# An attention and expert block on one core: other PSUM banks for some projections, combine weights and rotary pieces at other steps, and the last group's transposes on TensorE

## The chip, the cores and the metric

The kernel runs on one core of one Trainium2 chip. The metric is the time of one execution in microseconds on the device. The kernel before has a median of 499.74 us.

## The reference

With xn the layer norm of x (2 sequences of 1024 tokens, 128 features), the block returns x + attention(xn) + experts(xn), all in float32. The attention is:

```python
q = jnp.einsum('bsd,qd->bsq', x, wq)            # 16 heads of 64
kv_latent = jnp.einsum('bsd,ld->bsl', x, w_kv_down)   # 64 wide
k = jnp.einsum('bsl,ql->bsq', kv_latent, w_k_up)
v = jnp.einsum('bsl,ql->bsq', kv_latent, w_v_up)
q = q * cos + _rotate_half(q) * sin
k = k * cos + _rotate_half(k) * sin
scores = jnp.einsum('bhsd,bhtd->bhst', q, k) / jnp.sqrt(jnp.float32(D)) + causal
probs = jax.nn.softmax(scores, axis=-1)
out = jnp.einsum('bsq,dq->bsd', probs @ v, wo)
```

The experts are 16 SiLU networks (128 to 64 to 128) of which each token takes four, chosen through two of four groups and weighted by sigmoid scores, and one shared network 256 wide.

## The kernel before, in words

The program is written by hand for each engine, with semaphores; nothing reorders it. The names of the semaphores and lines are those of the code below.

The start (L311 to L413) is the layer norm, the weights' transposes, the latent rows (64 numbers for each token, `lat`), the routing on VectorE, and the shared expert in four blocks of 512 tokens. At the end of it the combine weights are transposed (L401), copied by ScalarE (L600), written to DRAM by SP (L265) and read back spread over partitions (L260).

The experts run in two passes (`PASSES`) of 16 steps: an up product (L495), SiLU on ScalarE (L610), a multiply by the spread combine weights on VectorE (L823, the gate, counted by `gated`), and two steps later the down product (L512). Between them stand eleven early rotary pieces (`early_pieces`): a piece is 256 tokens of q or k projected for a quad of heads (L375 for q, L377 and L378 for k), turned by VectorE (L703). The other 53 pieces come in the main loop, turned by ScalarE's copy and GpSimd.

The main loop works in `GRPS` = 64 groups. Group k is a pair of heads (rows a = 0 and 1) and two query blocks of 128 tokens, a long one (8, 7, 6 or 5 blocks of keys) and a short one (1, 2, 3 or 4), nine together. The short one's width goes by k % 4. In iteration k TensorE does, in this order:

- the short scores of group k + 1 (L428, PSUM banks 4 and 5, at most 512 wide) and the long ones (banks 0 to 3),
- the projection of group k - 4 (L482, banks 4 and 5), which multiplies the finished product by `mix` (value and output weights folded together),
- the products of group k - 3 (L469, bank 6): 18 matmuls of the latent rows with the transposed probabilities,
- one rotary piece (bank 7), up to k = 52.

VectorE takes the row maxima and adds the mask (L801, short ones first), transposes the group's probabilities in 32x32 blocks (L814, one half after the short maxima, one after the long) and takes reciprocals (L808). ScalarE takes the exponentials (L633), scales the projection of group k - 4 by the reciprocals (L626, `scaled`) between the short and the long ones, and copies the products of group k - 3 (L616, `oT`) between the two long ones. All its copies have line L538. GpSimd adds the scaled projection to `acc` (L888). SP sends each group's 32x32 blocks to their place in four transfers (L248, `exchange`), in all 256, and the stacks of turned q and k (L277). For that exchange the latent rows are kept in another order of tokens (`latp`, L252).

After group 63's scores TensorE has four rounds of projection and products left, then the last projection, its scaling, its add and the store (L304).

Each float32 matmul leaves two records in the trace, each transpose one.

## Time and profile before

| | us |
|---|---|
| median of 3 runs (499.51 to 504.91) | 499.74 |
| the profiled execution | 499.52 |
| its span, first to last instruction | 497.3 |
| TensorE matmuls busy | 458.0 (92%) |
| VectorE busy | 414.6 (83%) |
| ScalarE busy | 364.4 (73%) |
| GpSimd busy | 308.4 (62%) |

The engine names in the rows are PE (TensorE's matmuls), PEld (its weight loads), DVE (VectorE), ACT (ScalarE), POOL (GpSimd) and SPq (SyncE's queue of transfers). PEclk is the clock that TensorE was granted, as a share of 2.4 GHz. A shape such as 128x256 is partitions by elements. The ends of matmuls are modelled.

### The profile page before, as it was taken

How to read it: one execution, taken by the hardware profiler on the slowest of the kernel's cores; microseconds unless marked ns; L12 is line 12 of the kernel's file. 1: busy time of each engine (PE TensorE's matmuls, PEld its weight loads, DVE VectorE, ACT ScalarE, POOL GpSimd, SP SyncE). 2: the span in 40 equal slices, each digit the busy share in tenths (PEclk: the TensorE clock that was granted, in tenths of full speed). 3: DMA queues.
4: the chain of work that ended last, by engine and by line, in shares of the span. 5: the costliest groups of instructions: out<-in, count | busy, mean ns of one | idle time of the engine just before them, and what ended most of it. 6: DMA issues, size and time to landing. Idle time of an engine off the chain costs nothing.

```text
span 497.3 us, 12275 instructions
## 1 busy us (share of the span) xinstructions
PE 458.0 (92%) x4356; PEld 333.8 (67%) x4356; DVE 414.6 (83%) x863; ACT 364.4 (73%) x960; POOL 308.4 (62%) x257
## 2 busy tenths in 40 slices
PE   2898999997699999999999999999999999999875
PEld 2666777764376776777676767776777777666664
DVE  5693756648999999999999999998999999999950
ACT  2664132236698888889888889898888889888862
POOL 1013602300778889888988988898889888522242
PEclk9999899999899999999999999999999999999997
DMA  9712653700888889888888988888999989899883
GB/s 263 214 37 71 197 165 129 277 21 3 211 260 247 257 246 273 245 237 255 256 255 244 246 247 258 236 242 250 273 270 262 264 250 259 259 259 260 237 232 99
DMA packets 58877, 109.01 MB, mean 219 GB/s; under 512 B 10161, under 2 KB 17473, under 8 KB 58689
## 3 DMA queue, kind: packets, MB, share of 16 engines
q1 hardware_dynamic: 56256, 106.78, 74.7%
q10 hardware_dynamic: 2560, 1.45, 1.0%
q8 instruction: 35, 0.57, 0.4%
q14 instruction: 26, 0.20, 0.1%
HBM read 14.23 MB, written 1.18 MB: 31 GB/s over the span
## 4 chain that ended last, share of the span: by engine, by line
PE 70%; DVE 14%; issue 7%; DMA 4%; SPq 3%; ACT 1%; DVEq 0%; POOLq 0%; POOL 0%; ACTq 0%
PE ps L469 21%; PE ps L428 19%; PE ps L375 6%; DVE zig L814 6%; PE ps L482 5%; PE ps L512 5%; PE ps L495 5%; DVE prob L801 5%; SPq L248 2%; PE ps L377 2%; PE ps L378 1%; DMA acc<-x 1%; PE ps L391 1%; DMA qk<-roped 1%; PE ps L410 1%
## 5 line engine op out<-in xcount | busy, mean ns | idle before, releaser
L633 ACT ACTIVATE prob<-prob,negmax 128x1024 f32<-128x1024 f32 (+7 forms) x256 | 197.4, 772 | 30.3 <-DVE negmax L801 27.3
L801 DVE CUSTOM_DVE_ANT_0 prob<-ps,mask 128x1024 f32<-128x1024 f32 (+7 forms) x256 | 181.7, 746 | 21.4 <-PE ps L428 20.6
L814 DVE STREAM_TRANSPOSE zig<-prob 128x1152 f32<-128x1152 f32 x128 | 175.6, 1373 | 0.2 <-issue 0.2
L870 POOL TENSOR_TENSOR prod<-raw,rope 128x1024 f32<-128x1024 f32 x53 | 125.6, 2370 | 63.0 <-ACT raw L538 32.7
L428 PE MATMUL ps<-qk 64*128 64x512 f32 (+3 forms) x768 | 143.4, 504 | 7.9 <-DVE negmax L801 5.7
L469 PE MATMUL ps<-fastT,latp 128*64 128x128 f32 x2304 | 142.1, 278 | 1.4 <-DMA fastT<-zig 1.4
L469 PEld LDWEIGHTS ps<-fastT,latp 128*64 128x64 f32 x2304 | 126.5, 138 | 10.6 <-DMA fastT<-zig 1.6
L888 POOL TENSOR_TENSOR acc<-acc,scaled 128x256 f32<-128x256 f32 x128 | 93.6, 731 | 50.0 <-ACT scaled L538 45.0
L428 PEld LDWEIGHTS ps<-qk 64*128 64x128 f32 x768 | 66.3, 186 | 65.9 <-issue 47.5
L879 POOL TENSOR_TENSOR roped<-prod 128x512 f32<-128x512 f32 x64 | 84.3, 1316 | 35.1 <-DVE prod L703 30.5
L538 ACT ACTIVATE scaled<-ps,rden 128x128 f32<-128x128 f32 x256 | 73.1, 368 | 22.8 <-PE ps L482 21.5
L482 PEld LDWEIGHTS ps<-mix,oT 64*128 64x128 f32 x512 | 36.8, 187 | 30.5 <-issue 23.2
L610 ACT ACTIVATE hid<-ps 128x512 f32<-128x512 f32 x32 | 19.1, 597 | 46.3 <-PE ps L495 46.3
L482 PE MATMUL ps<-mix,oT 64*128 64x128 f32 x512 | 43.0, 284 | 10.9 <-DVE negmax L801 8.5
L823 DVE TENSOR_TENSOR hid<-hid,spread 128x512 f32<-128x512 f32 x32 | 24.9, 778 | 29.6 <-ACT hid L610 21.9
L633 ACT ACTIVATION_READ_ACCUMULATOR prob<-prob,negmax 128x1 f32 x256 | 49.2, 192 | 0.0
L512 PEld LDWEIGHTS ps<-down,hid 128*128 128x128 f32 x256 | 33.6, 195 | 11.1 <-issue 10.6
L375 PE MATMUL ps<-xT,wqT 128*128 128x256 f32 x128 | 35.8, 402 | 2.0 <-DVE prod L703 2.0
L512 PE MATMUL ps<-down,hid 128*128 128x128 f32 x256 | 34.1, 279 | 0.0
L495 PE MATMUL ps<-xT,up 128*128 128x512 f32 x64 | 33.6, 608 | 0.0
L538 ACT ACTIVATE raw<-ps 128x512 f32<-128x512 f32 x53 | 31.2, 589 | 0.0
L375 PEld LDWEIGHTS ps<-xT,wqT 128*128 128x128 f32 x128 | 22.3, 191 | 12.8 <-issue 7.1
(104 smaller groups left out, 260.7 us busy)
## 6 DMA issues: line engine op xcount, KB each, us to landing
fastT<-zig SPq DMA_DIRECT2D x256, 288.0 KB, 4.7
qk<-roped SPq DMA_DIRECT2D x32, 512.0 KB, 5.5
spread<-comb SPq DMA_DIRECT2D x64, 128.0 KB, 2.9
rope<-c_rope SPq DMA_DIRECT2D x1, 1536.0 KB, 11.1
acc<-x SPq DMA_DIRECT2D x2, 512.0 KB, 5.3
wq_raw<-wq ACTq DMA_DIRECT2D x1, 512.0 KB, 6.3
wo_raw<-wo ACTq DMA_DIRECT2D x1, 512.0 KB, 7.2
down<-e_down SPq DMA_DIRECT2D x1, 512.0 KB, 7.9
```

The costliest lines, as they stand in the source:

```text
L375: last = nc.tensor.matmul(to, wqT[:, w, :], xT[:, tokens], start=True, stop=True)
L428: mm = nc.tensor.matmul(to, qk[p][half, 0, rows], qk[p][half, 1, lo:hi], start=True, stop=True)
L469: last = nc.tensor.matmul(to, latp[:, first + kb, :], fastT[s][:, :, a, at, :], start=(at == 0), stop=(at == QB))
L482: last = nc.tensor.matmul(ps[:, 4 + a, c * P:(c + 1) * P], oT[k % 2][half, c * P:(c + 1) * P], mix[half, m0, :], start=True, stop=True)
L512: last = nc.tensor.matmul(ps[:, 4 + d // ECH, i * P:(i + 1) * P], hid[:, c, i * P:(i + 1) * P], down[:, c, :], start=(c == 0 and i == 0), ...
L538: return nc.scalar.activation(dst, src, ACT.Copy, scale=scale)
L633: nc.scalar.activation(row, row, ACT.Exp, bias=negmax[:, col:col + 1], scale=-1.0, accum_out=den[:, col:col + 1]).then_inc(exp_done, 1)
L801: nc.vector.tensor_tensor_reduce(row_sb(k, r), row_ps(k, r), mask[:, S - width:], -1.0, 3e38, ALU.add, ALU.min, accum_out=negmax[:, col:co ...
L814: nc.vector.transpose(zig[k % ZIGS][:, :, a].rearrange("p c b n -> p b c n"), prob[k % 2][a][:].rearrange("p (b c n) -> p b c n", b=QB + 1 ...
L870: nc.gpsimd.tensor_tensor(prod[:, e % 2], raw[:, e % 2].unsqueeze(2).broadcast_to([P, 2, 2, QW]), turns(e), ALU.mult).then_inc(rope_pool, 1)
L879: nc.gpsimd.tensor_tensor(roped[n % 2][:, z // 4, :, quarter(e)], prod[:, e % 2, 0], prod[:, e % 2, 1], ALU.add).then_inc(rot_done, 1)
L888: nc.gpsimd.tensor_tensor(rows, rows, scaled[k % 2][:, a], ALU.add).then_inc(ad_done, 1)
```

## The change

- The transposes of the combine weights and their copy move from behind the last block of the shared expert to one block earlier, and into bank 7.
- In the first pass the six early rotary pieces stand at steps 3 to 8, not 0 to 5.
- The projection of a group with k % 4 = 2 goes to banks 6 and 7, and the products of a group with k % 4 = 3 to bank 4. The waits follow.
- The last half of the second key stack is sent one exchange earlier.
- The last group (63) is not transposed by VectorE and SP: TensorE transposes its 18 blocks of probabilities, VectorE copies them, and its products use `nat`, latent rows in the natural order of tokens (tiles 8 to 15 are kept so, next to `latp`). It is taken ahead of group 62 (`at_position`). For these two groups VectorE scales and adds from PSUM into `acc`; ScalarE's scaling and GpSimd's adds of them go.
- The columns of maxima and sums have rings of six, not eight.

```diff
...
-RING = 8
+RING = 6
...
-    return [sum(EARLY[:w]) + k] if k < EARLY[w] else []
+    first = 0 if w else 3
+    return [sum(EARLY[:w]) + k - first] if first <= k < first + EARLY[w] else []
...
+def proj_bank(k, a):
+    return (6 if k % 4 == 2 else 4) + a
+def out_bank(k):
+    return 4 if k % 4 == 3 else 6
+def at_position(j):
+    return {GRPS - 2: GRPS - 1, GRPS - 1: GRPS - 2}.get(j, j)
+LAST_BANKS = [0, 1, 2, 3, 7]
...
-                sp.dma_start(latp[bass.ds(c, 32, step=4)], lat[32 * c:32 * c + 32]).then_inc(in_latp, 16)
+                sp.dma_start(latp[bass.ds(c, 32, step=4), 0:QB], lat[32 * c:32 * c + 32]).then_inc(in_latp, 16)
+                sp.dma_start(latp[bass.ds(c, 32, step=4), QB:], nat[32 * c:32 * c + 32]).then_inc(in_latp, 16)
...
-                exchange(k)
+                if k < GRPS - 1:
+                    exchange(k)
...
                     stack_half(n, 1, 0)
-                if k % 8 == 0 and 1 <= unit_of(k) < UNITS:
-                    stack_half(unit_of(k), 1, 1)
+                n = unit_of(k + 1)
+                if (k + 1) % 8 == 0 and 1 <= n < UNITS:
+                    stack_half(n, 1, 1)
                 if k == GRPS // 2 + LAG + 3:
...
-            for k in range(GRPS - 4, GRPS):
-                sp.wait_ge(ad_done, 2 * (k + 1))
+            for j in range(GRPS - 4, GRPS):
+                k = at_position(j)
+                if j < GRPS - 2:
+                    sp.wait_ge(ad_done, 2 * (j + 1))
+                else:
+                    sp.wait_ge(fin_done, 4 * (j - GRPS + 3))
                 lower_i, gap = SHORT[k % 4], LONG[k % 4] - SHORT[k % 4]
...
                 pe.wait_ge(shared_act, 2 * b)
-                if b == BLOCKS:
+                if b == BLOCKS - 1:
...
                     pe.wait_ge(comb_done, 1)
+                    pe.wait_ge(first_dve, 3)
                     for half in range(B):
-                        last = nc.tensor.transpose(ps[:, 5, half * P:(half + 1) * P],
+                        last = nc.tensor.transpose(ps[:, 7, half * P:(half + 1) * P],
                                                    route[:, 1, half * P:(half + 1) * P], ident[:])
...
-                        pe.wait_ge(scaled_done, 4 * (k - LAG - 2))
+                        pe.wait_ge(scaled_done, 4 * (k - LAG - 2 - (k % 4 == 0)))
+                    if k > LAG + 2 and k % 4 == 0:
+                        pe.wait_ge(o_done, k - LAG - 1)
...
-            def products(k):
+            def products(j):
+                k = at_position(j)
...
-                pe.wait_ge(in_fast[s], SWAPS * (k // RING4 + 1))
+                values = latp[:, first:first + QB, :]
+                if k == GRPS - 1:
+                    pe.wait_ge(last_dve, 5)
+                    values = nat
+                else:
+                    pe.wait_ge(in_fast[s], SWAPS * (k // RING4 + 1))
...
-                    pe.wait_ge(in_latp, 64)
+                    pe.wait_ge(in_latp, 128)
...
-                if k:
-                    pe.wait_ge(o_done, k)
+                if j:
+                    pe.wait_ge(o_done, j)
+                if out_bank(j) == 4:
+                    pe.wait_ge(max_done, min(4 * (j + LAG + 1) + 1, 4 * GRPS))
...
-                        to = ps[HD * a:HD * a + HD, 6, (r // 2) * P:(r // 2 + 1) * P]
-                        last = nc.tensor.matmul(to, latp[:, first + kb, :], fastT[s][:, :, a, at, :],
+                        to = ps[HD * a:HD * a + HD, out_bank(j), (r // 2) * P:(r // 2 + 1) * P]
+                        last = nc.tensor.matmul(to, values[:, kb, :], fastT[s][:, :, a, at, :],
...
-            def project(k):
+            def turn_last():
+                k = GRPS - 1
+                pe.wait_ge(max_done, 4 * GRPS)
+                pe.wait_ge(exp_done, 4 * GRPS)
+                for n in range(2 * (QB + 1)):
+                    a, at = n // (QB + 1), n % (QB + 1)
+                    last = nc.tensor.transpose(ps[:, LAST_BANKS[n // 4], n % 4 * P:(n % 4 + 1) * P],
+                                               prob[k % 2][a][:, at * P:(at + 1) * P], ident[:])
+                    if n % 4 == 3 or n == 2 * QB + 1:
+                        last.then_inc(last_pe, 1)
+            def project(j):
+                k = at_position(j)
...
-                pe.wait_ge(o_done, k + 1)
-                if k:
-                    pe.wait_ge(scaled_done, 4 * k)
-                pe.wait_ge(max_done, min(4 * (k + LAG + 2) + 2, 4 * GRPS))
+                pe.wait_ge(o_done, j + 1)
+                if j:
+                    pe.wait_ge(scaled_done, min(4 * j, 4 * (GRPS - 2)))
+                if j == GRPS - 2:
+                    pe.wait_ge(last_dve, 5)
+                if proj_bank(j, 0) == 6:
+                    pe.wait_ge(rope_act, min(j + LAG + 1, PIECES * UNITS - LATER))
+                else:
+                    pe.wait_ge(max_done, min(4 * (j + LAG + 2) + 2, 4 * GRPS))
...
-                        last = nc.tensor.matmul(ps[:, 4 + a, c * P:(c + 1) * P],
-                                                oT[k % 2][half, c * P:(c + 1) * P], mix[half, m0, :],
+                        last = nc.tensor.matmul(ps[:, proj_bank(j, a), c * P:(c + 1) * P],
+                                                oT[j % 2][half, c * P:(c + 1) * P], mix[half, m0, :],
...
+                if k == GRPS - 1:
+                    turn_last()
...
+                    if k > LAG and proj_bank(k - LAG - 1, 1) == 7:
+                        pe.wait_ge(scaled_done, 4 * (k - LAG))
...
-            copied(copy(lat[:].rearrange("p (b i) l -> p b i l", i=4), by_token[:, :, :, 0:LAT]))
+            copy(lat[:].rearrange("p (b i) l -> p b i l", i=4), by_token[:, 0:2, :, 0:LAT])
+            copied(copy(nat[:].rearrange("p (b i) l -> p b i l", i=4), by_token[:, 2:4, :, 0:LAT]))
...
                     nc.scalar.activation(hid_shared[:, b % 2, c, :], ps[:, 5 + c, :], ACT.Silu).then_inc(shared_act, 1)
-                if b == BLOCKS:
+                if b == BLOCKS - 1:
                     act.wait_ge(combT_pe, 1)
-                    copy(combT[:], ps[:, 5, 0:B * P].rearrange("p (h n) -> p h n", h=B)).then_inc(combT_done, 1)
+                    copy(combT[:], ps[:, 7, 0:B * P].rearrange("p (h n) -> p h n", h=B)).then_inc(combT_done, 1)
                 if b:
...
-                copy(oT[k % 2][:], ps[:, 6, 0:2 * P]).then_inc(o_done, 1)
+                copy(oT[k % 2][:], ps[:, out_bank(k), 0:2 * P]).then_inc(o_done, 1)
...
-                if k >= LAG + 1:
+                if LAG + 1 <= k < GRPS + LAG - 1:
...
                     row_max(k + 1, 3)
-                turn_fast(k, 0)
+                if k < GRPS - 1:
+                    turn_fast(k, 0)
                 if k + 1 < GRPS:
...
                     row_max(k + 1, 1)
-                turn_fast(k, 1)
+                if k < GRPS - 1:
+                    turn_fast(k, 1)
                 reciprocals(k)
+            def copy_last(n):
+                k, lo, hi = GRPS - 1, 4 * n, min(4 * n + 4, 2 * (QB + 1))
+                dve.wait_ge(last_pe, n + 1)
+                if n == 0:
+                    dve.wait_ge(pv_done, k - RING4 + 1)
+                to = fastT[k % RING4].rearrange("p q a b n -> p q (a b) n")[:, :, lo:hi].rearrange("p q m n -> p m q n")
+                nc.vector.tensor_copy(to, ps[:, LAST_BANKS[n], 0:(hi - lo) * P].rearrange(
+                    "p (m q n) -> p m q n", q=4, n=32)).then_inc(last_dve, 1)
+            def finish(j):
+                k = at_position(j)
+                lower_i, gap = SHORT[k % 4], LONG[k % 4] - SHORT[k % 4]
+                dve.wait_ge(ad_done, 2 * (k - 3))
+                for a in range(2):
+                    dve.wait_ge(proj_pe, 2 * j + a + 1)
+                    if a:
+                        dve.wait_ge(fin_done, 4 * (j - GRPS + 2) + 2)
+                    for c in range(2):
+                        col = ring_col(k, 2 * c + a)
+                        row = acc[:, unit_of(k) // QUADS * QB + lower_i + (1 - c) * gap, :]
+                        nc.vector.scalar_tensor_tensor(row, ps[:, proj_bank(j, a), c * P:(c + 1) * P],
+                                                       rden[:, col:col + 1], row, ALU.mult, ALU.add).then_inc(fin_done, 1)
+            for n in range(5):
+                copy_last(n)
+            dve.wait_ge(rden_done, GRPS)
+            for j in (GRPS - 2, GRPS - 1):
+                finish(j)
```

**First place: TensorE at the start of the experts.** L495 (L546 in the new program) is an up product, L375 (L398) a query piece, L512 (L563) a down product. Before:

```order
L495 MATMUL ps<-xT,up 128x512 [waits combT_done,first_dve]
L375 MATMUL ps<-xT,wqT 128x256 x2
L495 MATMUL ps<-xT,up 128x512
L375 MATMUL ps<-xT,wqT 128x256 x2
L495 MATMUL ps<-xT,up 128x512
L375 MATMUL ps<-xT,wqT 128x256 [waits rope_dve]
L375 MATMUL ps<-xT,wqT 128x256
L512 MATMUL ps<-down,hid 128x128 [waits added,shared_out_done,gated]
L512 MATMUL ps<-down,hid 128x128 x3
L495 MATMUL ps<-xT,up 128x512
```

Now:

```order
L546 MATMUL ps<-xT,up 128x512 [waits combT_done,first_dve]
L546 MATMUL ps<-xT,up 128x512 x2
L563 MATMUL ps<-down,hid 128x128 [waits added,shared_out_done,gated]
L563 MATMUL ps<-down,hid 128x128 x3
L546 MATMUL ps<-xT,up 128x512
L398 MATMUL ps<-xT,wqT 128x256 x2
L563 MATMUL ps<-down,hid 128x128 [waits gated]
L563 MATMUL ps<-down,hid 128x128 x3
L546 MATMUL ps<-xT,up 128x512 [waits silu_act]
L398 MATMUL ps<-xT,wqT 128x256 x2
```

The first three up products now follow each other, the first down product stands behind them, and the first rotary piece behind the fourth up product.

**Second place: TensorE in an iteration with k % 4 = 2 of the main loop**, from the second long score product on. `oT0` is the finished product, `fastT3` the transposed probabilities. Before:

```order
L428 MATMUL ps<-qk0 128x512 [waits max_done]
L428 MATMUL ps<-qk0 128x512
L428 MATMUL ps<-qk0 128x128 x2
L482 MATMUL ps<-mix,oT0 128x128 [waits max_done,scaled_done,o_done]
L482 MATMUL ps<-mix,oT0 128x128 x3
L469 MATMUL ps<-fastT3,latp 64x128 [waits o_done,in_fast3]
L469 MATMUL ps<-fastT3,latp 64x128 x17
L377 MATMUL ps<-lT,wkT 128x256 [waits rope_act]
L378 MATMUL ps<-lT,wkT 128x256
L377 MATMUL ps<-lT,wkT 128x256
L378 MATMUL ps<-lT,wkT 128x256
L428 MATMUL ps<-qk1 128x128 [waits scaled_done,max_done,in_qk1]
```

Now:

```order
L452 MATMUL ps<-qk0 128x512 [waits max_done]
L452 MATMUL ps<-qk0 128x512
L452 MATMUL ps<-qk0 128x128 x2
L533 MATMUL ps<-mix,oT0 128x128 [waits rope_act,scaled_done,o_done]
L533 MATMUL ps<-mix,oT0 128x128 x3
L503 MATMUL ps<-fastT3,latp 64x128 [waits max_done,o_done,in_fast3]
L503 MATMUL ps<-fastT3,latp 64x128 x17
L400 MATMUL ps<-lT,wkT 128x256 [waits scaled_done,rope_act]
L401 MATMUL ps<-lT,wkT 128x256
L400 MATMUL ps<-lT,wkT 128x256
L401 MATMUL ps<-lT,wkT 128x256
L452 MATMUL ps<-qk1 128x128 [waits scaled_done,o_done,max_done,in_qk1]
```

The instructions are the same; the projection no longer waits for maxima (`max_done`), the products do; the key piece waits for the projection's scaling (`scaled_done`), and the next short scores for ScalarE's copy of these products (`o_done`).

**Third place: TensorE after the last scores**, from the projection of group 59 on; `prob10` and `prob11` are group 63's probabilities. Before:

```order
L482 MATMUL ps<-mix,oT1 128x128 [waits max_done,scaled_done,o_done]
L482 MATMUL ps<-mix,oT1 128x128 x3
L469 MATMUL ps<-fastT0,latp 64x128 [waits o_done,in_fast0]
L469 MATMUL ps<-fastT0,latp 64x128 x17
L482 MATMUL ps<-mix,oT0 128x128 [waits max_done,scaled_done,o_done]
L482 MATMUL ps<-mix,oT0 128x128 x3
L469 MATMUL ps<-fastT1,latp 64x128 [waits o_done,in_fast1]
L469 MATMUL ps<-fastT1,latp 64x128 x17
```

Now:

```order
L533 MATMUL ps<-mix,oT1 128x128 [waits max_done,scaled_done,o_done]
L533 MATMUL ps<-mix,oT1 128x128 x3
L513 MATMUL ps<-ident,prob10 128x128 [waits exp_done,max_done]
L513 MATMUL ps<-ident,prob10 128x128 x8
L513 MATMUL ps<-ident,prob11 128x128 x9
L503 MATMUL ps<-fastT0,latp 64x128 [waits o_done,in_fast0]
L503 MATMUL ps<-fastT0,latp 64x128 x17
```

And now at the end, where `fastT3` with `nat` is group 63 and `fastT2` is group 62:

```order
L503 MATMUL ps<-fastT3,nat 64x128 [waits o_done,last_dve]
L503 MATMUL ps<-fastT3,nat 64x128 x17
L533 MATMUL ps<-mix,oT0 128x128 [waits last_dve,rope_act,scaled_done,o_done]
L533 MATMUL ps<-mix,oT0 128x128 x3
L503 MATMUL ps<-fastT2,latp 64x128 [waits max_done,o_done,in_fast2]
L503 MATMUL ps<-fastT2,latp 64x128 x17
L533 MATMUL ps<-mix,oT1 128x128 [waits max_done,scaled_done,o_done]
L533 MATMUL ps<-mix,oT1 128x128 x3
```

The 18 transposes (L513) stand between the projection of group 59 and the products of group 60. Group 63's products and projection come ahead of group 62's, and wait for VectorE's copies (`last_dve`) in place of the exchange.

## Rows read from the trace of the kernel before

**Rows 1.** Windows: us, busy us of each engine, granted clock, DMA share, GB/s.

```profile
60.00:80.00 20.00, 20.00 (x125) 15.22 (x124) 10.32 (x14) 6.15 (x11) 3.05 (x2) 1.00 0.51 166
...
200.00:250.00 50.00, 49.18 (x524) 36.14 (x520) 46.75 (x99) 44.25 (x122) 43.16 (x36) 1.00 0.88 251
...
400.00:450.00 50.00, 48.05 (x532) 34.75 (x528) 48.93 (x102) 44.05 (x122) 31.34 (x29) 1.00 0.90 259
```

**Rows 2.** Timeline, 38 to 62 us: start, us, engine, line, operation [idle before, releaser].

```profile
40.08 0.60 ACT L597 ACTIVATE hid_shared<-ps 128x512 f32<-128x512 f32 x1 [0.26 <-PE ps L391]
...
42.36 0.38 ACT L538 ACTIVATE combT<-ps 128x256 f32<-128x256 f32 x1
...
43.67 1.02 PE L495 MATMUL ps<-xT,up 128*128 128x512 f32 x2
...
48.16 0.69 DVE L823 TENSOR_TENSOR hid<-hid,spread 128x512 f32<-128x512 f32 x1 [7.59 <-DMA spread<-comb]
...
50.16 1.13 PE L375 MATMUL ps<-xT,wqT 128*128 128x256 f32 x4 [2.02 <-DVE prod L703]
```

**Rows 3.** Windows, columns as in rows 1 (the clock is the third last).

```profile
50.00:56.00 6.00, 5.84 (x24) 4.60 (x25) 4.26 (x7) 0.60 (x1) 4.56 (x3) 0.72 0.60 190
126.00:130.00 4.00, 2.48 (x16) 1.55 (x16) 4.00 (x11) 3.55 (x8) 2.54 (x2) 1.00 0.84 256
```

**Rows 4.** Timeline, 218 to 226 us: an iteration with a key piece, k % 4 = 2.

```profile
219.72 2.21 PE L428 MATMUL ps<-qk 64*128 64x512 f32 x12
...
222.34 0.71 PE L482 MATMUL ps<-mix,oT 64*128 64x128 f32 x8 [0.41 <-DVE negmax L801]
...
225.22 0.39 ACT L538 ACTIVATE oT<-ps 128x256 f32<-128x256 f32 x1
...
225.77 2.21 PE L428 MATMUL ps<-qk 64*128 64x128 f32 x12
```

**Rows 5.** Timeline, TensorE, 242 to 249 us: an iteration with a query piece.

```profile
242.47 2.21 PE L428 MATMUL ps<-qk 64*128 64x512 f32 x12
...
248.91 2.21 PE L428 MATMUL ps<-qk 64*128 64x128 f32 x12
```

**Rows 6.** Waits: who waited for whom, us in total, times, longest.

```profile
PE ps L482 <- DVE negmax L801: 8.5, 19, 0.6
...
PEld ps L428 <- DMA qk<-roped: 1.1, 2, 0.7
```

**Rows 7.** Timeline, 432 to 434 us: an iteration behind the last rotary piece.

```profile
432.40 0.38 ACT L538 ACTIVATE oT<-ps 128x256 f32<-128x256 f32 x1
...
433.41 0.26 DVE L801 CUSTOM_DVE_ANT_0 prob<-ps,mask 128x128 f32<-128x128 f32 x1
```

**Rows 8.** Timeline, 473 to 498 us: the drain.

```profile
476.17 0.19 ACT L633 ACTIVATION_READ_ACCUMULATOR prob<-prob,negmax 128x1 f32 x1
...
476.25 2.19 PE L469 MATMUL ps<-fastT,latp 128*64 128x128 f32 x36
...
478.92 0.72 PE L482 MATMUL ps<-mix,oT 64*128 64x128 f32 x8 [0.48 <-ACT oT L538]
...
484.32 3.76 PE L469 MATMUL ps<-fastT,latp 128*64 128x128 f32 x36 [1.37 <-DMA fastT<-zig]
...
491.87 0.71 PE L482 MATMUL ps<-mix,oT 64*128 64x128 f32 x8 [0.48 <-ACT oT L538]
...
492.70 1.14 ACT L538 ACTIVATE scaled<-ps,rden 128x128 f32<-128x128 f32 x4 [0.88 <-PE ps L482]
...
493.46 1.52 POOL L888 TENSOR_TENSOR acc<-acc,scaled 128x256 f32<-128x256 f32 x2 [1.78 <-ACT scaled L538]
```

**Rows 9.** By line: TensorE's transposes of wq, xn and wo.

```profile
L339 PE MATMUL ps<-ident,xn 128*128 128x128 f32 x16 | 2.6, 286 | 1.1 <-DVE xn L687 1.1
...
L325 PE MATMUL ps<-ident,wq_raw 128*128 128x128 f32 x8 | 2.0, 428 | 0.9 <-DMA wq_raw<-wq 0.9
...
L356 PE MATMUL ps<-ident,wo_raw 128*128 128x128 f32 x8 | 1.0, 272 | 0.0
```

More of the change, by code:

```diff
@@ L109, in block_kernel @@
         latp = sb("latp", [P, TILES, LAT], f32)
+        nat = sb("nat", [P, QB, LAT], f32)
         mix = sb("mix", [P, HEADS // 2, P], f32)
@@ L625, in scale_rows @@
                         col = ring_col(k, 2 * c + a)
-                        copy(scaled[k % 2][:, a, 1 - c, :], ps[:, 4 + a, c * P:(c + 1) * P],
+                        copy(scaled[k % 2][:, a, 1 - c, :], ps[:, proj_bank(k, a), c * P:(c + 1) * P],
                              rden[:, col:col + 1]).then_inc(scaled_done, 1)
@@ L892, in _ @@
             pool.wait_ge(added, 2 * BLOCKS)
-            for k in range(-1, GRPS + LAG + 1):
+            for k in range(-1, GRPS + LAG - 1):
                 if k >= LAG + 1:
```

3 lines of the change are left out of this document (2 added, 1 removed).

## The prediction

> **What bounds the kernel.** I read the windows first, with each engine's busy time by stage. From 60 us on TensorE is busy for all 20 us of a window, and at 200 to 250 us for 49.18 of 50 us, with VectorE at 46.75 and ScalarE at 44.25; at 400 to 450 us VectorE has 48.93 of 50 [rows 1]. So TensorE sets the pace through the experts and while rotary pieces are made (to iteration k = 52, about 425 us); after that VectorE does. Then I read the waits and the timeline where TensorE idles: at 48 us, at one projection in four, and in the drain from 475 us. The profiled execution took 499.52 us (span 497.3 and 2.2 around it); the median of the runs is 499.74. Sums are made against 499.5.
>
> **Edits that cost nothing.** Rings of six, two latent copies for one (ScalarE, with TensorE busy on its own queue then) and eight small transfers for four (SP then stands idle for the combine weights) have slack around them; I take 0, and 0 to 0.3 us as bounds.
>
> **Part 1, the start of the experts.** The transposed combine weights are copied at 42.36 us, and the first gating multiply that needs them, by way of two transfers, starts at 48.16 us. TensorE idles 2.02 us, from 48.14 to 50.16, because the third rotary piece needs VectorE's turn of the first, queued behind that gating multiply [rows 2]. After the change the transposes stand one shared-expert step earlier, so the copy can follow the SiLU that ends at 40.68 (40.08 + 0.60): 1.68 us sooner, and the first gate starts at 46.48 and is done at 47.17. The rotary pieces begin three steps later, so TensorE has only three up products (from 43.67, 1.02 us for one alone and 0.86 apart in a row, to about 46.3) before it needs that gate, and idles to about 47.3: 1.0 us in place of 2.0. All the work that is pushed back is still done, at TensorE's own pace, so this is worth 1.0 us. Behind the 2.02 us gap the granted clock falls to its lower level (1.2 GHz): its mean over 50 to 56 us is 0.72, with TensorE busy for 5.84 of them [rows 3], so 28% of 6, or 1.7 us of work, was lost. A 1.0 us gap should not bring this: at 126 to 130 us TensorE was busy for only 2.48 of 4 us and the clock was still 1.00 [rows 3]. Part 1: 1.0 + 1.7 = 2.7 us. Bounds: 1.0 if the clock falls all the same, 3.7 if no gap is left. TensorE is full from there to 110 us, so the gain is carried on.
>
> **Part 2, the banks.** In every fourth iteration (k % 4 = 2) the short scores are 512 wide and the projection into banks 4 and 5 waits 0.41 us for their row maxima. In all, 19 projections wait 8.5 us [rows 6]; of the kind in question 12 lie in the rotary phase (k = 6, 10 and so on to 50) and three behind it. With banks 6 and 7 that wait goes, worth 0.41 us each. But there are three new waits. (a) Products into bank 4 need the first row maximum: done long before. (b) The rotary piece into bank 7 needs the projection scaled out: that scaling ends about 0.9 us (one exponential) ahead of the copy at 225.22, so at 224.3; the piece, under 0.9 us long and over at 225.77, would start 0.41 earlier than now, at 224.5 or later: hidden, narrowly. (c) The next short scores go into bank 4 and need ScalarE's copy of the products. That copy starts at 225.22 and takes 0.39, so it ends 5.89 us after the scores' start at 219.72; ScalarE works without a gap from the first exponential, so nothing makes it earlier. The iteration took 6.05 (225.77 - 219.72) [rows 4]; it can fall to 5.93 or so, not to 5.64. Behind the waiting scores stand all of TensorE's work and VectorE's next maxima. That is with a key piece. With a query piece, 0.4 us longer on TensorE, the iteration took 6.44 (248.91 - 242.47) [rows 5], without its wait 6.03, above ScalarE's 5.93: the full 0.41 is kept. Pieces alternate: six iterations of each kind. Sum 6 x 0.41 + 6 x 0.10 = 3.1 us. Bounds: 0 (ScalarE's copy slips in both kinds) and 12 x 0.41 = 4.9. After k = 52 the three such iterations wait 0.60 us, but VectorE is the bound there. Its next row maximum starts at 433.41 with no wait on TensorE; the copy at 432.40 + 0.38 lets the scores go at 432.83, about 0.5 before they are read: just in time [rows 7]. I take 0 there, and 0.3 lost as a bound.
>
> **Part 3, the key stack's last half one exchange earlier.** Two scores wait for that transfer, at most 0.7 us, 1.1 in total [rows 6]; the first costs 0.24 us of TensorE's time, the second falls where VectorE is the bound. I take 0.3. Its price is one exchange behind it in SP's queue, some 1 us later, with several us before the products need it.
>
> **Part 4, the drain.** Before: the last exponential ends at 476.36 (476.17 + 0.19). Products at 476.25, 479.56, 484.32 and 489.20, a projection 2.67 us after each start at full clock; the third of these waits 1.37 us for the exchange and runs at half clock (3.76 for 2.19), since the gaps before it let the clock fall. The last projection starts at 491.87, the last GpSimd add ends at 494.98, and the span ends 2.3 us later [rows 8]. After: TensorE has the projection before at 475.6, then waits for the exponential and turns 18 blocks. Eight transposes of wo took 1.0 us together, the last 0.27 of it alone, so 0.11 each, 2.0 in all [rows 9]: 476.45 to 478.45. VectorE copies five banks at about 0.7 each (the 128x512 multiply of rows 2 took 0.69), done by 480.7; the products that need them come third. Its own transposes of the last group (2.6 us) and four transfers go. Now four rounds of 3.31 us (2.67 and 0.64) run: products at 478.45, 481.76, 485.07 (the turned group) and 488.38 (its neighbour, whose exchange had landed by 484.32 before). The last projection starts at 491.05, that is 0.8 earlier: the wait (1.4) and the half clock (1.6) pay for the 2.2 of the turn. Then VectorE adds from PSUM directly. It can start as ScalarE did, 0.83 after the projection's start, at 491.88; four 128x128 steps at 0.28, as ScalarE's four took 1.14 at 492.70 [rows 8], end at 493.0, against 494.98. Part 4: 2.0, less 0.1 for a wait between the two pairs: 1.9 us. Bounds for the four steps are 0.7 (as many columns as the multiply of rows 2) and 3.0 (GpSimd's pair took 1.52), so 0 to 2.3 us.
>
> The transposes' clock: the eight transposes of wq took 428 ns each and the 16 of xn, a few us later, 286 [rows 9], and up to the end of these TensorE had run nothing but transposes: so it rose to full clock (2.4 GHz) on them. By the Trainium skill (TensorE: Matmul & The Clock Gate, Part 4: PE-mode transpose) transposes don't count as TensorE being busy, and full rate does not engage for them. The trace disagrees with it, so I keep the full clock; by that rule the first products after the turn would be slow, and the time that of rival C.
>
> **Sum.** 2.7 + 3.1 + 0.3 + 1.9 = 8.0 us: 499.5 - 8.0 = 491.5 us. A measurement of this kernel tells about 1% (5.0 us) from no change, so the faster side begins at 494.7.
>
> **Rivals.**
> A. The banks give nothing: the copy's wait, with no weights loaded ahead of it, takes back what the projection's wait gave, in both kinds of iteration. For it: the two paths lie within 0.1 us in the query kind. Against it: ScalarE's chain hangs on the scores' start alone. 491.5 + 3.1 = 494.6.
> B. The banks give all 12 x 0.41, if ScalarE's chain shrinks too. 491.5 - 1.8 = 489.7. Against it stands the gapless ScalarE of rows 4.
> C. Transposes leave TensorE idle as far as the clock is concerned: from 474.5 to 478.45 there would be only one projection, and the next products run at half clock, which cost 3.76 - 2.19 = 1.6 us at 484 us: 493.1.
> D. The gap at 46 us is longer than I think or still brings the half clock: 491.5 + 1.7 = 493.2.
> E. Slower: the wait for the copy paces the whole loop. Late scores delay VectorE's maxima, these the exponentials, these the next copy. The other parts give 4.9 us, so each of the 15 iterations would have to lose 0.33 us just to reach no change, and at 0.7 each the time is 499.5 - 4.9 + 10.5 = 505.1. Against it: VectorE has idle time in the rotary phase (3.25 of 50 us) and ScalarE more [rows 1], so a delay of 0.1 is taken up.
>
> **How the numbers follow.** Forecast 0.50, A 0.13, B 0.10, C 0.10, D 0.12, E 0.05. Range: from B with half a microsecond of the smaller terms, 488.8, to A with the same, 495.2. Faster by over 1%: all but E and half of A, so 0.86; I take 0.84. Same 0.13, slower 0.03.
>
> **What would show it.** Right: one gap of about 1 us at 46 and clock 1.00 at 50 to 55 us; 12 projections with no wait on row maxima; scores of k % 4 = 3 held by ScalarE's copy in the key iterations;  18 transposes in 2 us at 468 and all products behind them at 2.19; last accumulate about 1.9 us after the last projection starts. Wrong: a stretch at 0.50 in the drain, new DMA waits at products, or a loop no shorter.

## The result and the profile after

The changed kernel takes 495.31 us (median of 20 runs, 491.43 to 500.21), the kernel before 499.15 us beside it (20 runs, 496.80 to 504.91). The ratio is 0.9921, 95% interval 0.9896 to 0.9946: 3.8 us faster, where 8.0 were forecast. The fastest run is at the forecast 491.5 us; half of the runs are 3.9 us or more above the fastest. The profiled execution is the slowest of the 20 (500.21 us, span 498.1), and 5.2 us of it were lost ahead of everything that the change touches: the first product of the experts starts at 48.85 us instead of 43.67. So this profile is read for its parts, not for its total.

Windows of the profile after (us, busy us of each engine, granted clock, DMA share, GB/s), beside [rows 1] and [rows 3]:

```profile
200.00:250.00 50.00, 48.77 (x530) 36.27 (x530) 47.01 (x96) 43.97 (x124) 44.12 (x36) 1.00 0.92 258
400.00:450.00 50.00, 47.54 (x539) 35.32 (x536) 48.86 (x102) 44.11 (x125) 33.05 (x30) 1.00 0.90 248
50.00:56.00 6.00, 5.27 (x27) 3.49 (x26) 2.08 (x3) 2.30 (x4) 0.99 (x1) 1.00 0.67 196
...
18.00:29.00 11.00, 10.71 (x37) 8.47 (x38) 3.29 (x9) 3.61 (x7) 0.00 (x0) 0.53 0.34 131
```

The last row is the lost start (TensorE busy, at its lower clock). Behind the gap at the start of the experts the clock is now 1.00, where it was 0.72. The waits, beside [rows 6]:

```profile
PEld ps L452 <- DMA qk<-roped: 7.0, 5, 2.3
...
PE ps L452 <- DMA qk<-roped: 5.0, 4, 1.9
...
PE ps L452 <- ACT oT L593: 3.8, 7, 1.3
...
PE ps L533 <- DVE negmax L857: 1.4, 3, 0.6
```

The projections' waits on row maxima fell from 8.5 us to 1.4. In their place stand the expected waits on ScalarE's copy (L593), and waits that were not expected: the scores (L452) wait four times, 5.0 us in all, for the stacks of queries and keys. In TensorE's timeline one query iteration, one key iteration (beside [rows 5] and [rows 4]) and one group that waits for its stack:

```profile
243.92 2.21 PE L452 MATMUL ps<-qk 64*128 64x512 f32 x12
245.96 0.61 PE L533 MATMUL ps<-mix,oT 64*128 64x128 f32 x8
...
249.77 0.93 PE L452 MATMUL ps<-qk 64*128 64x128 f32 x6
```
```profile
266.86 2.21 PE L452 MATMUL ps<-qk 64*128 64x512 f32 x12
...
272.72 1.35 PE L452 MATMUL ps<-qk 64*128 64x128 f32 x8 [0.42 <-ACT oT L593]
```
```profile
204.29 2.21 PE L452 MATMUL ps<-qk 64*128 64x128 f32 x12 [0.80 <-DMA qk<-roped]
```

Both kinds of iteration now take about 5.85 us: 5.85 with a query piece, where it took 6.44, and 5.86 with a key piece, where it took 6.05. The stack awaited at 204.29 left SP's queue at 198.76:

```profile
196.98 1.73 SPq L264 DMA_DIRECT2D fastT<-zig  x1
198.76 0.60 SPq L294 DMA_DIRECT2D qk<-roped  x1
199.46 6.74 SPq L264 DMA_DIRECT2D fastT<-zig  x5
```

The same stack in the kernel before, and the scores that need it:

```profile
195.47 0.65 SPq L277 DMA_DIRECT2D qk<-roped  x1
196.58 4.00 SPq L248 DMA_DIRECT2D fastT<-zig  x4
```
```profile
202.64 1.78 PE L428 MATMUL ps<-qk 64*128 64x128 f32 x10
```

Before, 7.2 us lay between issue and use, and such a transfer takes 5.5 to land; after, 5.5 us lay between, and it takes 5.6 (the list of transfers). SP's queue idled 84.4 us on VectorE's transposes before and 50.0 us after:

```profile
SPq L248 <- DVE zig L814: 84.4, 53, 23.8
```
```profile
SPq L264 <- DVE zig L870: 50.0, 27, 24.3
```

The drain, beside [rows 8]:

```profile
478.05 0.71 PE L533 MATMUL ps<-mix,oT 64*128 64x128 f32 x8 [1.19 <-ACT oT L593]
...
478.95 2.16 PE L513 MATMUL ps<-ident,prob 128*128 128x128 f32 x18 [0.19 <-ACT prob L689]
479.62 2.81 DVE L911 COPY fastT<-ps 128x512 f32<-128x512 f32 x5 [0.60 <-PE ps L513]
...
481.04 2.19 PE L503 MATMUL ps<-fastT,latp 128*64 128x128 f32 x36
...
487.67 2.19 PE L503 MATMUL ps<-fastT,nat 128*64 128x128 f32 x36
...
493.65 0.71 PE L533 MATMUL ps<-mix,oT 64*128 64x128 f32 x8 [0.48 <-ACT oT L593]
494.46 1.32 DVE L925 SCALAR_TENSOR_TENSOR acc<-ps,rden,acc 128x128 f32<-128x128 f32 x4 [1.96 <-PE ps L533]
```

No stretch of it is at the lower clock and no product waits for a transfer. From the scores of the last group to the end it takes 26.0 us (472.09 to 498.08), before 27.8 (469.48 to 497.29).

### The profile page after: what moved, and what is told of

Its sections match the earlier page's. It is cut to its first block, busy times and chain, and to the rows that moved or that the text cites. A ratio compares the mean times of both kernels' runs of the same rounds, so it can differ in the third digit from the quotient of the medians.

```text
span 498.1 us, 12336 instructions
## 1 busy us (share of the span) xinstructions
PE 460.7 (92%) x4374; PEld 338.5 (68%) x4374; DVE 417.0 (84%) x874; ACT 359.0 (72%) x953; POOL 305.3 (61%) x253
## 2 busy tenths in 40 slices
DMA packets 58492, 107.83 MB, mean 216 GB/s; under 512 B 10160, under 2 KB 17472, under 8 KB 58304
## 4 chain that ended last, share of the span: by engine, by line
PE 55%; DVE 16%; issue 9%; SPq 9%; DMA 8%; ACT 2%; DVEq 0%
PE ps L452 15%; PE ps L503 14%; SPq L264 8%; DVE zig L870 7%; PE ps L563 5%; DVE prob L857 5%; PE ps L546 5%; PE ps L398 5%; DMA qk<-roped 5%; PE ps L533 3%; PE ps L368 1%; PE ps L400 1%; DMA fastT<-zig 1%; DMA acc<-x 1%; PE ps L414 1%
## 5 line engine op out<-in xcount | busy, mean ns | idle before, releaser
L870 DVE STREAM_TRANSPOSE zig<-prob 128x1152 f32<-128x1152 f32 x126 | 173.0, 1373 | 0.3 <-issue 0.2
L452 PE MATMUL ps<-qk 64*128 64x512 f32 (+3 forms) x768 | 145.1, 508 | 15.6 <-DVE negmax L857 5.1
L503 PE MATMUL ps<-fastT,latp 128*64 128x128 f32 x2268 | 138.3, 276 | 0.0
L503 PEld LDWEIGHTS ps<-fastT,latp 128*64 128x64 f32 x2268 | 123.1, 137 | 9.0 <-issue 1.8
L975 POOL TENSOR_TENSOR acc<-acc,scaled 128x256 f32<-128x256 f32 x124 | 90.6, 731 | 47.1 <-ACT scaled L593 42.3
L452 PEld LDWEIGHTS ps<-qk 64*128 64x128 f32 x768 | 67.7, 188 | 74.2 <-issue 50.7
L593 ACT ACTIVATE scaled<-ps,rden 128x128 f32<-128x128 f32 x248 | 70.3, 365 | 21.8 <-PE ps L533 20.5
L879 DVE TENSOR_TENSOR hid<-hid,spread 128x512 f32<-128x512 f32 x32 | 26.3, 821 | 27.8 <-ACT hid L666 16.5
L563 PEld LDWEIGHTS ps<-down,hid 128*128 128x128 f32 x256 | 32.8, 192 | 11.3 <-issue 9.1
L398 PE MATMUL ps<-xT,wqT 128*128 128x256 f32 x128 | 35.6, 400 | 0.0
L563 PE MATMUL ps<-down,hid 128*128 128x128 f32 x256 | 33.5, 276 | 0.7 <-DVE hid L879 0.7
L546 PE MATMUL ps<-xT,up 128*128 128x512 f32 x64 | 32.4, 594 | 0.0
L593 ACT ACTIVATE raw<-ps 128x512 f32<-128x512 f32 x53 | 31.1, 587 | 0.0
L593 ACT ACTIVATE oT<-ps 128x256 f32<-128x256 f32 x64 | 23.7, 371 | 8.3 <-PE ps L503 8.3
```

Source lines behind the costliest of these rows:

```text
L398: last = nc.tensor.matmul(to, wqT[:, w, :], xT[:, tokens], start=True, stop=True)
L452: mm = nc.tensor.matmul(to, qk[p][half, 0, rows], qk[p][half, 1, lo:hi], start=True, stop=True)
L503: last = nc.tensor.matmul(to, values[:, kb, :], fastT[s][:, :, a, at, :], start=(at == 0), stop=(at == QB))
L563: last = nc.tensor.matmul(ps[:, 4 + d // ECH, i * P:(i + 1) * P], hid[:, c, i * P:(i + 1) * P], down[:, c, :], start=(c == 0 and i == 0), ...
L593: return nc.scalar.activation(dst, src, ACT.Copy, scale=scale)
L870: nc.vector.transpose(zig[k % ZIGS][:, :, a].rearrange("p c b n -> p b c n"), prob[k % 2][a][:].rearrange("p (b c n) -> p b c n", b=QB + 1 ...
```

## The experiments

The runs stand in five groups (e1 to e4, e5 to e8, f, g, k). Each ratio is against the kernel before, run in the same group (medians 499.21, 500.30, 500.51, 500.32 and 498.47 us). Below, the loop's period means the time from one group's short scores to those eight groups on: 46.27 us before (150 to 380 us).

### e1 to e4: the earlier stack and the banks

```
 e1: for k ...:                    # back behind exchange 8n
-                n = unit_of(k + 1)
-                if (k + 1) % 8 == 0 and 1 <= n < UNITS:
-                    stack_half(n, 1, 1)
+                if k % 8 == 0 and 1 <= unit_of(k) < UNITS:
+                    stack_half(unit_of(k), 1, 1)
 e2: the reverse of this edit, made in the kernel before
 e3: the kernel after with (and the waits that belong to it)
-    return (6 if k % 4 == 2 else 4) + a
+    return (6 if k == GRPS - 2 else 4) + a
-    return 4 if k % 4 == 3 else 6
+    return 4 if k == GRPS - 1 else 6
 e4: the edits of e1 and e3 together: only the early copy and the drain are left
```

> The changed kernel with one part undone: the last half of the second key stack is sent behind exchange 8n again, not behind exchange 8n - 1. Theory Q (SP's queue): two 512 KB stack transfers within 7 us start a backlog in that queue which is never worked off, so the first half-stack of the next unit lands late (waits of 0.8 to 1.9 us on qk in the profile after). Then this kernel is faster than the changed one: 490 to 493 us, ratio to before 0.980 to 0.987, SP idle waiting for VectorE's transposes about 80 us in total (before 84.4, after 50.0), and no wait on qk above 0.5 us. Theory B (the banks): the wait for ScalarE's copy is what costs; then this stays at about 495 us (0.992) and the waits on qk do not matter. Theory C (the clock): runs differ by how often the clock falls; then also about 495.

> The kernel before with only the earlier sending of the last half-stack. Theory Q: slower than before or much more scattered, 499 to 504 us (ratio 1.000 to 1.010), SP's idle time waiting for the transposes falls from 84 to about 50 us and waits on qk of 0.5 to 2 us appear. Theories B and C: 0.2 to 0.4 us faster than before, no new waits.

> The changed kernel with the banks as before in the main loop (projections in 4 and 5, products in 6; only the last two groups keep the new ones). Theory Q: the banks are worth about 3 us as forecast, so this is 0 to 3 us slower than the changed kernel, less if the backlog eats the gain: 495 to 498 us. Theory B: the banks cost time, so this is faster than the changed kernel: 491 to 494.

> Both undone: the start of the experts and the drain alone are left of the change. By my sum 2.7 + 1.9 = 4.6 us under before: 494.6 us, ratio 0.991. Theory Q: 3 us slower than e1. Theory B: no slower than e1.

Measured: e1 497.72 us, ratio 0.9967 (0.9935 to 0.9999); e2 498.12, 0.9987 (0.9959 to 1.0014); e3 496.09, 0.9944 (0.9917 to 0.9971); e4 498.95, 0.9998 (0.9969 to 1.0028). My first theory, that the earlier stack had made the transfers late, fell: without it the medians are not lower but higher, by 2.3 us (e1 beside after, by the ratios; their intervals overlap a little) and 2.9 us (e4 beside e3), and e1's waits are longer than those of after. Put into the kernel before by itself (e2), the earlier stack shows nothing clear of the noise, 0.6 us, and no wait on a stack.

```profile
PE ps L451 <- DMA qk<-roped: 10.0, 8, 2.9
```

With the banks as before (e3) these waits are 0.8 us, and without the earlier stack too (e4) none shows. Yet e4's median says that the early copy and the drain give nothing, while its profile (496.44 us, its fastest run) has both gains. So the medians held something that scatters and that the parts don't show. Theory T was formed from this: the transfers of the loop are at their limit.

### e5 to e8: half the bytes, another queue

```
 e5 (in the kernel after), e6 (in the kernel before), in exchange(k), from k = RING4 on:
-    sp.dma_start(fastT[s][:, qi], zig[k % ZIGS][32 * qi:32 * qi + 32])
+    sp.dma_start(fastT[s][:, qi, 0], zig[k % ZIGS][32 * qi:32 * qi + 32, :, 0])
 e7: stack_half(n, 0, 1) leaves SP's queue; in ScalarE's loop, behind its last softmax_exp:
+    if (k + 3) % 8 == 0 and 1 <= n < UNITS:
+        act.wait_ge(long_done, 2 * (8 * n - 4))
+        act.wait_ge(rot_done, PIECES * (n + 1))
+        nc.scalar.dma_start(qk[0][:, 1, :], roped[n % 2][...]).then_inc(in_qk[0], 16)
 e8: the kernel after, unchanged
```

> The changed kernel with half the bytes in every exchange from the fifth on (one of the two heads; the other half of fastT keeps what an earlier exchange left, so the attention output is wrong): the same number of transfers and issues on SP's queue, the same work on every engine. Theory T (the loop now runs at the limit of the transfers: TensorE waits for half key and query stacks that land late, and how late differs from execution to execution): those waits on DMA qk are gone, SP's mean issue time falls from 1.2 us to under 0.9, SP's idle time on zig rises from 50 to over 90 us, and the time falls to 490 to 492 with runs close together. Rival S (the scatter and the loss come from the half clock at the start of the program, transfers have slack): the median stays at 495 and the scatter at 9 us.

> The kernel before with the same halved exchanges (the attention output is wrong in the same way). Theory T: the kernel before shows no wait on DMA qk, so it gains little, 498 to 499.5, and the change measured between these two halved kernels is the forecast 7.5 to 8 us. Rival S: 499 and 495, a difference of 4. If the kernel before falls by 3 us or more too, transfers already cost it time in a way that its profile does not show as a wait.

> The changed kernel with the half stack that TensorE waits for (pair 0, keys, seven of them) issued by ScalarE in the iteration after the one in which SP's queue has it, so that it doesn't stand behind two late exchanges. Theory T, if what is late is the place in SP's queue: the waits on DMA qk fall from 5 us to under 1, the median to 492 to 493.5. If what is late is the transfer itself (the 16 DMA engines are full): the stack lands as late, or ScalarE waits for GpSimd's last rotary piece and the projections with it, and the time is 495 or more.

> The changed kernel itself once more, beside the three others on one chip and with a second profile. Median 494 to 496.5. Theory T: if this profile has another time than the 500.2 us of the first, the difference is in the waits on DMA qk (5.0 us there) and in the start (5 us of half clock there), and in nothing else.

Measured: e5 490.53 us (489.71 to 491.71), ratio 0.9806 (0.9758 to 0.9854); e6 496.07, 0.9922 (0.9893 to 0.9951); e7 496.88, 0.9925 (0.9891 to 0.9960); e8 496.12 (493.94 to 501.13), 0.9937 (0.9899 to 0.9975). With the same instructions and half the bytes the kernel takes 5.6 us less than e8 and the scatter falls from 7 us to 2. A window of e5:

```profile
200.00:250.00 50.00, 49.56 (x537) 36.81 (x535) 47.65 (x100) 43.89 (x124) 44.07 (x35) 1.00 0.58 147
```

TensorE is busy for 49.56 us instead of 48.77. Rival S fell. The number of packets is the same in both profiles (58,492 in the list of transfers), and from 150 to 450 us the 16 engines' share falls from 0.91 to 0.60, so it is the bytes that fill them, not the packets. In e8's profile (span 498.5) three scores wait 8.4 us for stacks, the longest at 433.71, and the gap costs more than its length, since the clock falls too:

```profile
433.71 2.50 PE L452 MATMUL ps<-qk 64*128 64x128 f32 x8 [4.96 <-DMA qk<-roped]
```
```profile
430.00:438.00 8.00, 4.29 (x16) 2.24 (x18) 2.61 (x8) 1.58 (x6) 0.00 (x0) 0.64 0.93 254
```

e7 tells what is late. ScalarE issued the stack shown above 7.3 us ahead of its scores instead of 5.5, and they waited 0.72 us all the same:

```profile
193.10 0.58 ACTq L710 DMA_DIRECT2D qk<-roped  x1
...
200.36 2.21 PE L448 MATMUL ps<-qk 64*128 64x128 f32 x12 [0.72 <-DMA qk<-roped]
```

In the list of transfers ScalarE's take 6.0 us to land, and in all the waits were 4.2 us, not under 1: the transfers are the limit, not this stack's place in the queue. This is the Trainium skill's rule too (DMA: Bandwidth & Descriptors, Issuing engines are not separate DMA queues): transfers run on the same 16 engines whoever issues them. Only these seven transfers left SP's queue; sharing out the exchanges over several queues was not tried.

e6 gained 4.2 us, more than its expectation; f1 to f4 say why. Its profiled execution took 1145 us with the matmuls at about twice their duration, and so did that of f1, the same kernel; why is open, and neither is used.

### f1 to f4: each part with the transfers out of the way

f1 is e6 again. f2 is the early copy alone, f3 the banks alone (with the last two groups), f4 the drain alone, all with halved exchanges. f2, f3, f4 and g3 also keep the two latent copies and the rings of six.

> The kernel before with half the bytes in every exchange from the fifth on, again, for its profile and as the base of the three that follow (attention output wrong in the same way in all four). Theory T: 494.5 to 497 as before, SP's mean issue time under 0.9 us, and a main loop of the same length as in the profile of before (46.27 us for eight groups) if transfers cost before nothing in its profiled execution.

> Only the early combT copy and the shifted first rotary pieces (with the two latent copies and rings of six), exchanges halved: the part alone, with transfers out of the way. The prediction's term was 2.7 us: 493 to 494 beside f1's 496. If the clock falls elsewhere instead (the stretch 108 to 132 us showed 0.8 to 0.9 in the kernels with this edit), it gives 1.5 us or less.

> Only the other banks for products and projections (with the last two groups too), exchanges halved. The prediction's term was 3.1 us; by the loop period of 45.49 against 46.27 us in the profiles it is 4.9 between the 8th and the 56th group: 491 to 492 beside f1's 496 by theory T, 493 by the forecast's term.

> Only the end (last group turned by TensorE, order of the last two swapped, sums on VectorE), exchanges halved. The prediction's term was 1.9, the profiles with it show 1.65 to 1.8 less from the last scores to the end: 494.2 to 494.5 beside f1's 496. If it gives nothing here, the end was not what the profiles show.

Measured: f1 495.73, f2 494.13 (494.05 to 495.26), f3 491.37 (490.03 to 491.51), f4 497.55 us (495.75 to 498.31). So the early copy gives 1.6 us, the banks 4.4, and the drain costs 1.8. Most of the last is the halving's doing. From the last group's scores to the end f3, with the old drain, takes 24.65 us (464.38 to 489.03), f4, with the new one, 26.17: halved transfers shorten the exchange that the old drain waits for [rows 8] (27.8 us there), by f3's profile 3.2 of e6's 4.2 us. The new drain takes 26.0 to 26.2 us with whole or halved exchanges.

### g1 to g4: how sharp the edge is, the drain, and a way round

```
 g1: e5's edit for k % 4 == 0 only: a tenth of the loop's bytes less
 g2: the kernel before, and behind each exchange(k):
+    sp.dma_start(dump[k], rope[:, 0, 0:256]).then_inc(in_dump, 16)
 g3: the kernel before with the new drain only, whole exchanges
 g4: the kernel after with
-EARLY = [6, 5]
+EARLY = [6, 6]
-                n = unit_of(k + 4)          # and (k + 4) % 8 -> (k + 5) % 8
+                n = unit_of(k + 5)
```

> The changed kernel with half the bytes in every fourth exchange only (k % 4 == 0, from the fifth on; the attention output of these groups is wrong): a tenth fewer bytes in the main loop, 10.2 instead of 11.3 MB for eight groups. Theory T with a sharp edge (the loop asks for about 250 GB/s and gets just that): waits on DMA qk under 1 us, median 490.5 to 492.5, scatter under 4 us. If the cost goes with the load rather than with an edge: one fifth of what half bytes gave (5 us), so 494 to 495.

> The kernel before with one more transfer of 128 KB behind each exchange (rows of rope to DRAM that nobody reads; output as before): a ninth more bytes in the main loop. The prediction's picture, in which transfers have slack in the kernel before, expects no more than 1 us, 499 to 500.5. Theory T expects the same waits as in the kernel after (DMA qk, perhaps fastT) and 505 or more: at 250 GB/s the 12.3 MB of eight groups take 49 us instead of 46.3, seven times.

> The kernel before with only the new end, full exchanges. The prediction's term 1.9; the profiles with this end show 1.65 to 1.8 less from the last scores to the end, so 0.9965 of before (497.5 to 498 on a chip where before gives 499.2) if the scatter of the loop lets it be seen. The halved kernels had it 1.5 us slower, which theory T puts down to the old end waiting for the last exchange: with full bytes that must be gone.

> The changed kernel with one more rotary piece in the second pass of the experts (EARLY 6, 6) and so every later piece one group earlier, and the key half stack of pair 0 one exchange earlier in SP's queue. If the stack is late because of its place: waits on DMA qk under 1 us in the loop, 491.5 to 493.5, a version that beats both. If the engines' rate of 250 GB/s is the limit, the backlog comes back as waits elsewhere (fastT, zig) and the median stays at 494.5 to 496.

Measured: g1 490.00 us (489.64 to 490.34), ratio 0.9816 (0.9787 to 0.9844); g2 541.62 (537.58 to 547.72), 1.0820 (1.0774 to 1.0867); g3 502.29, 1.0038 (0.9995 to 1.0080); g4 494.44 (492.81 to 495.80), 0.9904 (0.9870 to 0.9938).

A tenth of the bytes brings all that half of them brought, and 9% more costs the kernel before 41 us (a ninth of the exchanges' bytes, an eleventh of all). The edge is sharp. The 8.4 MB added would take 33 us at 254 GB/s; g2's clock is lower besides (0.97 from 150 to 450 us), and its drain takes 33.8 us for 27.8. For each eight groups 32 transfers of 288 KB and 4 of 512 KB are issued, 11.5 MB (the expectations take a KB as 1000 bytes, and so have 11.3): 249 GB/s at the 46.27 us of before, 254 at the 45.49 us that after takes where nothing waits for a stack (243.92 to 289.41), 228 in g1, and 272 in g2 at before's pace. Windows of g1 and of g2:

```profile
200.00:250.00 50.00, 49.56 (x536) 36.83 (x532) 47.65 (x94) 43.88 (x124) 44.86 (x36) 1.00 0.85 225
```
```profile
200.00:250.00 50.00, 45.92 (x483) 33.37 (x481) 43.74 (x89) 41.16 (x113) 40.83 (x33) 1.00 0.90 254
400.00:450.00 50.00, 44.63 (x446) 31.92 (x448) 39.64 (x79) 36.92 (x104) 36.60 (x29) 0.93 0.88 244
```

Asked for 272, g2 gets 254, at a share of 0.90, about the share and rate that [rows 1] have for the kernel before. Its waits and the chain of work that ended last:

```profile
PE ps L432 <- DMA qk<-roped: 27.0, 13, 4.2
...
PE ps L473 <- DMA fastT<-zig: 4.7, 3, 2.4
```
```profile
SPq 36%; PE 33%; DMA 13%; DVE 10%; issue 5%; ACT 1%; POOLq 0%; DVEq 0%; POOL 0%; ACTq 0%
```

By the Trainium skill (DMA: Bandwidth & Descriptors, Where 436 GB/s comes from) transfers from SBUF to SBUF are bound by the fabric at 435 GB/s, and by that the loop would have had slack. The measurement decides: from 150 to 450 us each of the 13 profiles with whole exchanges shows 250 to 256 GB/s at a share of 0.89 to 0.92, however late its stacks are, and g1 232 at 0.87. It is a limit of these transfers and not of the engines as such: at 14 to 20 us, with the loads from DRAM, the kernel before moves 338 GB/s at a share of 1.12. Why the loop's transfers stop at 250 no run shows.

g3's profile (span 496.8) has the drain 1.65 us shorter than before, but its median does not have it: the ratio's interval begins at 0.9995, and 0.9965 was expected. Five of its 12 runs and six of the 18 of before lie above 504.5 us; among the others g3's median is 499.7, that of before 499.8. So the drain's gain shows in profiles and in no run time.

### k1 and k2: is g4 better than the kernel after?

> g4's kernel again, beside the kernel after. If the late place of the key stack is a cost of its own: 1.5 to 2.5 us below k2's median and a scatter of some 3 us, no wait on DMA qk in the loop, and what the transfers still cost standing as waits of VectorE's transposes on fastT. If g4's profile was luck: the two medians within 1 us.

> The changed kernel once more beside k1: median 494.5 to 497, runs from 491.5 to 501, waits on DMA qk of 3 to 9 us in the profile.

Measured: k1 495.70 us (492.70 to 500.26, and one run of 660.99, whose cause is open), ratio 0.9932 (0.9901 to 0.9963); k2 495.29 (493.92 to 496.13), 0.9925 (0.9892 to 0.9958). They are equal, so g4 is no better version. Its waits on stacks are gone, and VectorE's transposes wait for the exchange that last read their buffer instead:

```profile
DVE zig L870 <- DMA fastT<-zig: 6.1, 6, 1.7
```

Two of the three profiles of after show such waits too, of 0.4 and 1.0 us. An earlier issue moves the backlog from one user to another; only fewer bytes take it away.

## Why the prediction was wrong, by its own steps

**Part 1, 2.7 us: the size was right between these two profiles, and it is neither always lost before nor always kept after.** From the first up product of the experts to the first scores the profile took 66.99 us before and 64.03 after: 2.96 us. The gap is 0.73 us and the clock behind it 1.00, so rival D fell:

```profile
52.31 1.16 PE L563 MATMUL ps<-down,hid 128*128 128x128 f32 x8 [0.73 <-DVE hid L879]
```

The 1.7 us of the term, the fall of the clock behind the gap of 2 us, is not certain in the kernel before. Five profiles with its start show 0.72 from 50 to 56 us; the sixth, e2's, has the same gap, 1.98 us, and then the full clock, and takes 65.29 us for the stretch. Its window:

```profile
50.00:56.00 6.00, 6.00 (x35) 4.84 (x36) 5.86 (x6) 1.18 (x2) 4.47 (x3) 1.00 0.61 182
```

Nor does the stretch of 126 to 130 us [rows 3] bear out that the clock stays up there: in k2 it shows 0.50. In five of the twelve profiles with this edit the next 40 us, to the scores of group 7, take 1.2 to 1.6 us longer than 39.3, and in none of the six without it. There TensorE's clock falls as attention starts; e8 (40.84 us) and k2 (39.13), the same kernel (us, TensorE busy, granted clock, DMA share, GB/s):

```profile
116.00:120.00 4.00, 4.00 (x16) 0.72 0.02 4
...
132.00:136.00 4.00, 4.00 (x34) 0.58 0.86 210
```
```profile
116.00:120.00 4.00, 3.25 (x16) 1.00 0.02 4
...
132.00:136.00 4.00, 4.00 (x46) 0.91 0.84 182
```

f2's 1.6 us is what is left in the median. Why the edit makes that fall likelier was not tried.

**Part 2, 3.1 us: the mechanism was right, and the term too small.** 5.85 us for both kinds is 0.20 less with a key piece (0.10 in the sum) and 0.59 less with a query piece (0.41): 6 x 0.20 + 6 x 0.59 = 4.7 us; f3 measured 4.4. What was mis-sized is the worth of a removed wait, taken for its idle time alone. Before, the projection behind the first scores of [rows 5] was this:

```profile
245.08 0.71 PE L482 MATMUL ps<-mix,oT 64*128 64x128 f32 x8 [0.41 <-DVE negmax L801]
```

It starts 2.61 us after its scores (242.47), in the kernel after 2.04 (243.92, 245.96): the wait of 0.41 had cost 0.57. I read the other 0.16 as the overlap of matmuls that run on without a stop; it is a reading, as the ends of matmuls are modelled. ScalarE's copy binds the key kind as forecast (0.42 us). Rivals A and E fell; rival B had nearly the right sum, not the right reason, as ScalarE was no limit in the query kind.

**Part 3, 0.3 us, and "with several us before the products need it": the step that failed.** The sum has no term for the transfers. Part 3, the one place where it looks at them, priced the move by one exchange's issue, found slack at the products, and never asked when the stacks are due or how much more the 16 engines could carry. [Rows 1] had the hint, 0.88 and 0.90 with 251 and 259 GB/s; I read the rows for TensorE and VectorE only. A loop 1.7% shorter asks for 254 GB/s in place of 249, and the runs show no more than 250 to 256 to be had over the loop: the banks shorten the loop by 4.7 us and the late stacks take 5 us (after beside e5 and g1). That is not the earlier stack's doing: in kernels with the early copy and the new drain it gives 2 to 3 us by the medians (e1 beside after, e4 beside e3), far over the term, if the medians that scatter can be trusted; in the kernel before (e2) its 0.6 us is within the noise. "Or new DMA waits" was named as a sign of being wrong, at the products; they came at the scores.

**Part 4, 1.9 us: right in the profile, not seen in run times.** It is 1.8 us in the profile after, but g3's median and f4's do not have it. The transposes took 2.16 us (2.0), at full clock with products of 2.19 behind them, so rival C fell. By the Trainium skill (TensorE: Matmul & The Clock Gate, Part 4: PE-mode transpose) transposes don't count as TensorE being busy; the 2.19 us behind them do not agree with that. As for VectorE's part, the four accumulates took 1.32 us (1.1), and the first of them starts 0.81 after the projection.

**The sum.** Without the transfers' limit the stretches of the profiles add up to 3.0 + 4.7 + 1.8 = 9.5, which gives 490.0 us from 499.5, and that is what g1 measured with a tenth of the bytes gone. In part this is luck: by the medians of the halved kernels the parts are 1.6 and 4.4, and 1.4 for the drain (its loss of 1.8 set against the 3.2 that halving gave the old one), 7.4 in all. In the working of the range and the chances are two slips: B less half a microsecond is 489.2, not 488.8, and all but E and half of A is 0.885, not 0.86; neither bears on the forecast. That the fastest run stands at the forecast is the work of errors of both signs. The limit takes 5 to 6 us back, in most runs and not in all. What differs between executions that land their stacks in time and those that don't is open, and so are the runs of 504 to 510 us that before itself has in every group: no profile caught one. Open too is why e4, whose profile has both gains and no late stack, is no faster than before by its median.

## What to carry to other kernels

A DMA share of about 0.9 in the loop can be a bound like an engine's busy share: before making the loop shorter, work out the bytes of an iteration by its new length and compare with the highest GB/s that windows with the same kind of transfers show. Test such a limit by halving the bytes with all instructions kept, then by taking a tenth away; if runs that scattered come together, it was the limit; here issuing a stack earlier (g4) or seven of them from another queue (e7) did not help. And a wait taken out of TensorE's stream can give back more than its idle time (here 0.57 us for 0.41).

## What the runs showed of the hardware

Transfers between SBUF tiles of 288 KB and 512 KB levelled off at 250 to 256 GB/s over 300 us and a share of 0.89 to 0.92 of the 16 engines, whether 11.5 or 12.6 MB were asked for in eight groups, and 9% more bytes cost 8% of the whole kernel. The share is a poor measure of how near the edge is: g1 has 0.87 and no late stack, the kernel before 0.89 and 0.6 us of waits on stacks, after 0.91 and 5.0. SP's idle time on VectorE's transposes falls with the load (169.5 us in e5, 84.4 before, 50.0 after, 35.0 in g2), but it does not rank the waits either: e8 has 66.4 and 8.4 us of waits, g3 48.3 and 0.7. Eighteen transposes in a row kept TensorE at full clock. At three places the clock differed from one execution to the next where the code is the same: 18 to 29 us (5.2 us lost in the profile after), 50 to 56 us (0.72 before, 1.00 in e2, whose edit lies elsewhere) and 116 to 136 us.
